# A cross attention in slots: the spread moved behind the weighing, the first sum folded, and units projected one slot later

**Profiler page.** The page is one execution under the profiler, slowest core; times in us unless marked ns, Lnnn a source line. Parts: engine busy times, 40 slices in busy tenths (PEclk is TensorE's granted clock), DMA queues, the critical chain, the costliest instruction groups (busy, mean ns, idle before and its releaser), DMA issues. The chain is left out here.

```text
span 1665.7 us, 26077 instructions
## 1 busy us (share of the span) xinstructions
PE 1489.6 (89%) x8332; PEld 854.5 (51%) x8332; DVE 1285.2 (77%) x2581; ACT 1029.1 (62%) x2439; POOL 1144.7 (69%) x1065
## 2 busy tenths in 40 slices
PE   6598697757789999999899999999999999999897
PEld 5477365433544555455455555545545555554454
DVE  7876577879578778788877878887887887878755
ACT  3364474843377767666767766676766666666452
POOL 2363471112559789988888998888998888887542
PEclk9799798979899999999999999999999999999899
DMA  3000831020000001000000100000000000000010
GB/s 101 1 3 2 297 109 39 1 73 0 32 2 13 14 1 41 13 1 1 1 1 1 41 1 1 1 0 1 14 28 1 1 1 1 1 1 1 10 49 26
DMA packets 30944, 38.48 MB, mean 23 GB/s; under 512 B 4948, under 2 KB 26456, under 8 KB 30808
## 3 DMA queue, kind: packets, MB, share of 16 engines
q1 hardware_dynamic: 30808, 36.82, 6.9%
HBM read 35.76 MB, written 1.05 MB: 22 GB/s over the span
## 5 line engine op out<-in xcount | busy, mean ns | idle before, releaser
L2166 POOL TENSOR_TENSOR stream_acc<-stream_acc,stream_weights 128x512 f32<-128x512 f32 (+1 forms) x404 | 527.8, 1306 | 80.9 <-ACT stream_weights L2059 59.9
L1988 PE MATMUL stream_banks<-stream_weights,stream_v 128*128 128x512 f32 (+1 forms) x876 | 453.7, 602 | 0.0
L2238 DVE TENSOR_TENSOR stream_most<-stream_most,stream_banks 128x512 f32<-128x512 f32 (+1 forms) x416 | 284.2, 683 | 167.5 <-ACT stream_weights L2053 151.0
L2053 ACT COPY stream_weights<-stream_banks 128x512 f32<-128x512 f32 (+1 forms) x438 | 255.9, 585 | 248.8 <-PE stream_banks L1956 235.3
L2059 ACT ACTIVATE stream_weights<-stream_weights 128x512 f32<-128x512 f32 (+1 forms) x438 | 277.8, 635 | 57.1 <-DVE stream_weights L2224 54.0
L2224 DVE TENSOR_TENSOR stream_weights<-stream_weights,stream_banks 128x512 f32<-128x512 f32 (+1 forms) x438 | 296.2, 679 | 2.0 <-PE stream_banks L1977 0.7
L1956 PE MATMUL stream_banks<-stream_q_t_hi,stream_k_t_hi 128*128 128x512 bf16 (+1 forms) x480 | 182.1, 379 | 13.2 <-DVE stream_most L2238 12.3
L1956 PE MATMUL stream_banks<-stream_q_t_hi,stream_k_t_lo 128*128 128x512 bf16 (+1 forms) x480 | 181.9, 379 | 0.0
L1956 PE MATMUL stream_banks<-stream_q_t_lo,stream_k_t_hi 128*128 128x512 bf16 (+1 forms) x480 | 181.8, 379 | 0.0
L2173 POOL TENSOR_TENSOR stream_by_cos<-stream_by_cos,stream_by_sin 128x256 f32<-128x256 f32 x192 | 135.0, 724 | 66.3 <-DVE stream_by_sin L2280 65.8
L1988 PEld LDWEIGHTS stream_banks<-stream_weights,stream_v 128*128 128x128 f32 (+1 forms) x876 | 141.6, 190 | 28.4 <-issue 5.3
(11 more groups left out here) (443 smaller groups left out, 3087.6 us busy)
## 6 DMA issues: line engine op xcount, KB each, us to landing
memory_raw_t<-in_ctx_t SPq DMA_DIRECT2D x4, 1601.0 KB, 9.0
memory_raw<-in_ctx SPq DMA_DIRECT2D x4, 1536.0 KB
row_ctx_t<-in_ctx_t SPq DMA_DIRECT2D x6, 512.0 KB, 3.8
early_raw<-in_L_xattn_Wq SPq DMA_DIRECT2D x4, 512.0 KB, 3.9
early_raw<-in_L_xattn_Wo SPq DMA_DIRECT2D x4, 512.0 KB, 3.8
row_ctx_t<-in_ctx_t SPq DMA_DIRECT2D x1, 1601.0 KB, 6.9
moe_raw_up<-in_L_ffn_wi SPq DMA_DIRECT2D x6, 256.0 KB, 4.9
model_x<-in_x SPq DMA_DIRECT2D x1, 1024.0 KB, 5.4
```

The lines of the kernel that those rows point to most:

```text
L1988: nc.tensor.matmul(ps[:, 2 + n, :], v[0:r, g % 2, t, :], room(step)[0:r], start=(t == 0), stop=(t == KT - 1)).then_inc(weighed, 1)
L2053: nc.scalar.copy(room(step)[0:r], ps[0:r, step % 2, :]).then_inc(copied, 1)
L2166: nc.gpsimd.tensor_tensor(acc[0:r, h % 2, :], acc[0:r, h % 2, :], room(step)[0:r], ALU.add).then_inc(acc_ready, 1)
L2238: nc.vector.tensor_tensor(most[0:r], most[0:r], ps[0:r, step % 2, :], ALU.max).then_inc(maxed, 1)
```

**Timings so far.**

| | before |
|---|---|
| median of 3 executions | 1666.85 us (1666.79 to 1671.85) |
| the profiled execution | 1667.46 us, span 1665.7 us |
| PE busy in the span | 1489.6 us (89%) |
| DVE busy | 1285.2 us (77%) |
| ACT busy | 1029.1 us (62%) |
| POOL busy | 1144.7 us (69%) |

**Reference program.**

```python
q = _rms_norm((draft_hidden @ Wq.T).reshape(bsz, draft_len, H, HD), q_norm_w).transpose(0, 2, 1, 3)
kv_in = jnp.concatenate([context_hidden, draft_hidden], axis=1)
k = _rms_norm((kv_in @ Wk.T).reshape(bsz, total_len, KVH, HD), k_norm_w).transpose(0, 2, 1, 3)
v = (kv_in @ Wv.T).reshape(bsz, total_len, KVH, HD).transpose(0, 2, 1, 3)
q = _rope(q, draft_position_ids)
k = _rope(k, full_position_ids)
scores = jnp.einsum('bhqd,bhkd->bhqk', q, jnp.repeat(k, N_REP, axis=1)) * SCALE
probs = jax.nn.softmax(scores, axis=-1)
attn = jnp.einsum('bhqk,bhkd->bhqd', probs, jnp.repeat(v, N_REP, axis=1))
return attn.transpose(0, 2, 1, 3).reshape(bsz, draft_len, H * HD) @ Wo.T
```

**Change tried.** Units are projected one slot later (AHEAD is 26 in place of 27). The slots in which a unit is turned and in which GpSimd adds up and normalises are the same as before in absolute number, so the turn now falls in the one slot of five that has no projection; the second part of a key unit is rotated in the unit's slot 5 in place of 6, again the same absolute slot as before. The first part's squares, values and rotation, and the second part's squares and values, come one absolute slot later than before. On TensorE the spread is issued behind the weighing of its slot. On GpSimd the first sum of a half adds the first two steps' exponentials, where before the first was copied and the second added to it; a room whose contents are a half's first step is therefore free only when the second has been added.

```diff
-AHEAD = 27
+AHEAD = 26
...
 def turn_of(u):
 
-    return start_of(u) + 2 * EVERY + (EVERY if u < UNITS else 0)
+    return start_of(u) + 2 * EVERY - 1 + (EVERY if u < UNITS else 0)
...
-        def maxima(step):
+        def after_first(step):
 
             return step - step // STEPS
...
                 def sum_up(h):
                     wait_bank6("sum", h)
                     if h < LAST:
-                        pe.wait_ge(acc_ready, STEPS * (h + 1))
+                        pe.wait_ge(acc_ready, after_first(STEPS * (h + 1) - 1))
...
                     else:
-                        pe.wait_ge(acc_ready, STEPS * h + REST)
+                        pe.wait_ge(acc_ready, after_first(STEPS * h + REST - 1))
...
                     for h in pass_at(slot, FLAT_LATE):
                         turn_top(h)
-                    for h in pass_at(slot, SPREAD_LATE):
-                        spread(h)
                     for u in turns_in(slot):
                         turn(u)
...
                     if 0 <= slot - WEIGH < ALL:
                         weigh(slot - WEIGH)
+                    for h in pass_at(slot, SPREAD_LATE):
+                        spread(h)
...
                     if step >= ROOMS:
                         ac.wait_ge(weighed, step - ROOMS + 1)
-                        ac.wait_ge(acc_ready, step - ROOMS + 1)
+                        ac.wait_ge(acc_ready, after_first(step - ROOMS + (1 if (step - ROOMS) % STEPS == 0 else 0)))
...
+                    if t == 0:
+                        return
                     gp.wait_ge(p_ready, step + 1)
-                    if t == 0:
+                    if t == 1:
                         if h >= 2:
                             gp.wait_ge(sum_ready, h - 1)
-                        nc.gpsimd.tensor_copy(acc[:, h % 2, :], room(step)).then_inc(acc_ready, 1)
+                        nc.gpsimd.tensor_tensor(acc[:, h % 2, :], room(step - 1), room(step), ALU.add).then_inc(acc_ready, 1)
                     else:
-                        gp.wait_ge(acc_ready, step)
+                        gp.wait_ge(acc_ready, after_first(step - 1))
                         nc.gpsimd.tensor_tensor(acc[0:r, h % 2, :], acc[0:r, h % 2, :], room(step)[0:r], ALU.add).then_inc(acc_ready, 1)
...
+                    for u in units_at(slot, 6):
+                        add_up(u)
                     for u in units_at(slot, 7):
-                        add_up(u)
-                    for u in units_at(slot, 8):
                         normalise(u)
...
-                    for u in units_at(slot, 6):
+                    for u in units_at(slot, 5):
                         if unit(u)[1] >= QT:
                             rotate(u, 1)
```

More of the change, by code:

```diff
@@ L1951, in score @@
                     elif step >= 2:
-                        pe.wait_ge(maxed, maxima(step - 2))
+                        pe.wait_ge(maxed, after_first(step - 2))
                     else:
@@ L1960, in turn_most @@
                 def turn_most(h):
-                    pe.wait_ge(maxed, maxima(STEPS * (h + 1) - 1))
+                    pe.wait_ge(maxed, after_first(STEPS * (h + 1) - 1))
                     wait_bank6("tops", h)
@@ L2236, in keep_most @@
                     else:
-                        ve.wait_ge(maxed, maxima(step - 1))
+                        ve.wait_ge(maxed, after_first(step - 1))
                         nc.vector.tensor_tensor(most[0:r], most[0:r], ps[0:r, step % 2, :], ALU.max).then_inc(maxed, 1)
```

**Predicted.** TensorE was taken to set the time in the cross attention. From 1666.9 us, less 8 (spread), 1 (restarts) and 5 (other waits), plus 2 (later second rotations, earlier turn), the forecast was 1655 us, range 1645 to 1664.

**Effect.** About level: a run takes 0.37% less time than it did.

The changed kernel takes 1663.56 us (median of 11 executions, 1657.7 to 1666.95), the kernel before 1668.55 us (median of 11, 1666.19 to 1671.85). The ratio is 0.9963, with a 95% interval of 0.9949 to 0.9978: faster by 0.37%. The two medians lie 5.0 us apart, the means of the same executions 6.1 us. 1655 us was forecast, with a range of 1645 to 1664 us, so the median stands at the range's slow end, at less than half of the forecast gain of 12 us. The profiled execution took 1659.41 us (span 1657.6 us); it is one of the faster ones, so its 8.1 us against the profiled execution of before are more than the medians show.

A forecast was written before the change was run, and what follows sets the result against it.

The forecast's parts named there:

- restarts: TensorE in the cross attention: about 1 us of pipeline restarts was to go along with the idle time before the spread.
- The bound: Cross attention: TensorE sets the time, with work in all but some 20 of 900 us; its columns stay as they are.
- Term 1: TensorE's idle time before the spread, released by VectorE's last lowering: 8 of 10.1 us were to go.
- Term 2: TensorE's other idle time, before scores (5.6 us), turns (3.8) and sums (2.6): 5 us back as slots even out.
- Term 3: ScalarE squares, takes values and casts the turned unit in one slot; second rotations about 1 us later: 2 us charged.
- the rival: GpSimd normalises too late for the earlier turn; a third of 96 turns wait 0.6 us more: 1675 us; slower: 0.08.
- The fold as mere slack: Folded first sum on GpSimd: saves a 0.61 us copy a half, 20 us in all, but off the path.

**Why the direction was right and the gain less than half of the forecast.**

The forecast was 12 us: 8 from the wait before the spread and 1 of restarts with it, 5 from the other waits of TensorE, less 2 for the units' tighter chain. Measured were 5.0 us by the medians (1668.55 to 1663.56), 6.1 us by the means. The second layer's cross attention runs through 16 groups, each one batch row and key head. Eight of them are quiet here, and six long: 1, 3, 5, 7, 9 and 11, in which the rotation angles, sines and last tables of the next batch row are computed beside the group's own steps.

**The bound, TensorE in the cross attention: right for half of it.** The forecast took TensorE to set the time everywhere. In the eight quiet groups it counts as idle for 0.3 us in 67, and a group takes 67.8 us before and 67.1 us after. In the six long ones the next batch row's arithmetic sets part of the time: with that arithmetic shrunk to 8 columns in the kernel before, they fall from 436.7 us together to 412.3 us.

**The main cause of the measured outcome.** The quiet groups keep what they win, 5.6 us in all in the traces; the six long ones win the wait before the spread and lose that and more elsewhere (436.7 to 439.4 us). With the next batch row's arithmetic shrunk to 8 columns on VectorE, ScalarE and GpSimd, the same change is worth 10.8 us by the medians (1642.82 to 1632.02 us) and 10.4 us by the means, and the long groups win 3.1 us instead of losing 2.6. So in the full kernel this arithmetic takes back 4 to 6 us by the means and the medians, two fifths to a half of what the change is worth without it. It was shrunk on the three engines at once, so their shares are not shown.

**Term 1, 8 of the spread's 10.1 us go: right as a wait, wrong as a gain.** The line of the spread in the changed kernel, whole span, and what ended the idle time before it:

```profile
  DVE stream_weights L2226: 0.9, 1
```

The 10.1 us became 0.9 us. With the spread alone moved the kernel took 1658.11 us (ratio 0.9935, 0.9915 to 0.9955), so taken by itself the term was not too large. Two things failed in it. First, where the wait lay: 8.0 of the 10.1 us stood in the six long groups, 0.2 us in each quiet one, and in the changed kernel the long groups lost it again to other waits. The quiet groups won more than their rows of idle time had, since a matmul's duration covers part of a wait: 0.39 us between a score's last matmul and the spread counted as 0.23 us idle. With the spread alone moved, the eight won 3.7 us, where 1.9 us had counted as idle before the spread. The forecast's 1 us of restarts, for which it named no row, is the term for this, and it was too small. Second, the adding up: the units' shift alone wins 0.5 us in each quiet group, the spread alone 0.5 us, both together 0.7 us, because in the slots around the spread they fill the same wait. Over eight groups that is some 2 us (an estimate from these three numbers).

**Term 2, 5 us back from the other waits: wrong in sign.** This is the step that failed most. From 600 to 1500 us the waits of scores, turns, maxima's turns and sums came to 12.6 us before (5.6, 3.8, 0.6 and 2.6) and to 19.5 us in the changed kernel, counting of the scores only what is put down to VectorE (8.2, 8.1, 3.0 and 0.2). They were read as what uneven slots cost; the slots did even out as forecast (1.51 and 2.60 us became 2.16 and 1.95), but the two together take 4.11 us either way, and these waits were not in the quiet groups at all. All of them lay in the long groups, where TensorE waits for VectorE or GpSimd, and evening out TensorE's slots does not help that.

**The sines are where it shows best.** The timeline of the changed kernel in group 5, a long one, start and duration in us; the block is ScalarE's, and the last rows are what it ends:

```profile
819.79 1.28 ACT L1629 ACT_TABLE_LOAD   x1
...
821.08 1.01 ACT L1629 ACTIVATE early_sin<-early_angle 128x960 f32<-128x960 f32 x1
...
821.99 0.99 ACT L1630 ACTIVATE cross_turns<-early_angle 128x960 f32<-128x960 f32 x1
...
823.01 1.10 ACT L1631 ACTIVATE early_angle<-cross_turns,model_half_pi 128x960 f32<-128x960 f32 x1
824.02 0.56 ACT L2053 COPY stream_weights<-stream_banks 128x512 f32<-128x512 f32 x1
824.60 1.28 ACT L2059 ACT_TABLE_LOAD   x1
824.61 0.69 DVE L2240 TENSOR_TENSOR stream_most<-stream_most,stream_banks 128x512 f32<-128x512 f32 x1 [3.31 <-ACT stream_weights L2053]
...
825.58 0.38 PE L1956 MATMUL stream_banks<-stream_q_t_lo,stream_k_t_hi 128*128 128x512 bf16 x1 [2.27 <-DVE stream_most L2240]
...
826.43 0.57 ACT L2095 CAST stream_q_t_hi<-stream_banks 128x512 bf16<-128x512 f32 x1
...
828.37 0.66 PE L1964 MATMUL stream_banks<-model_ident,stream_most 128*128 128x128 f32 x4 [1.53 <-DVE stream_most L2240]
```

From 819.79 to 824.02 us ScalarE copies no scores, so VectorE waits 3.31 us and TensorE 2.27 us (some 0.2 us of it is the score's first matmul, whose record is missing); a second table load keeps it back once more, and the turn of the maxima waits 1.53 us. The same place before the change, where the wait was 1.17 us and the turn of the maxima waited 0.31 us:

```profile
829.11 0.69 DVE L2238 TENSOR_TENSOR stream_most<-stream_most,stream_banks 128x512 f32<-128x512 f32 x1 [2.52 <-ACT stream_weights L2053]
...
829.85 0.41 PE L1956 MATMUL stream_banks<-stream_q_t_hi,stream_k_t_hi 128*65 128x512 bf16 x1 [1.17 <-DVE stream_most L2238]
...
834.05 0.66 PE L1964 MATMUL stream_banks<-model_ident,stream_most 128*128 128x128 f32 x4 [0.31 <-DVE stream_most L2238]
```

With the units a slot later the block meets other work of TensorE: from 819.0 to 829.3 us it is busy 6.50 of 10.3 us, before the change 9.45 of 11.0 us from 823.9 us. Over slots 163 to 165, before took 9.49 us, 2.13 more than the same slots of a batch row with the arithmetic shrunk (7.36); the changed kernel took 10.67 us, 3.96 more than its own 6.71. That is 1.8 us more here, and 1.7 and 2.7 us in the same slots of groups 1 and 9, the last with TensorE at half clock for 6.8 us. With the sines put a slot earlier these slots took 10.9 us in group 9 and 11.6 and 11.8 us, with half clock, in groups 1 and 5; the kernel took 1662.41 us, so the old slot is no cure.

**Term 3, 2 us for the tighter chain, and the rival it came from.** The rival was that GpSimd normalises too late for the earlier turn. It happened, in part: from 600 to 1500 us the turns wait 8.1 us for it, 3.8 before. With the next batch row's arithmetic shrunk the changed kernel's turns wait for it not at all in that stretch (0.0 us):

```profile
L1941 PE MATMUL stream_banks<-model_ident,stream_normed 128*128 128x128 f32 x299 | 45.4, 273 | 0.0
```

The 2 us were thus too few for what all three engines took. The rival's 1675 us, the forecast and 32 turns that wait 0.6 us more, were too many: over the whole cross attention's long groups the turns wait 9.6 us for 3.8, and the quiet groups' turns never wait.

**The fold as mere slack: right within what the times resolve.** The whole change without it took 1661.17 us (ratio 0.9951, 0.9935 to 0.9968), with it 1663.56 us (0.9963, 0.9949 to 0.9978).

What stays open: whether the spread alone (1658.11 us) is faster than the whole change; the intervals of the two ratios (0.9915 to 0.9955 and 0.9949 to 0.9978) still meet. How the loss in group 1 (72.9 to 76.5 us; 75.6 us with the units' shift alone, 71.8 us with the spread alone) divides between VectorE's angles and GpSimd's turn wasn't tried.

**What to carry to other kernels.**

Split a stretch into its repeating periods before adding up its waits: a group of idle time that is 8 us in 900 may lie only in the periods where another engine sets the pace, and filling it there moves it to the next instruction. Two reorderings that fill the same wait are worth no more than the larger one there, not their sum. Before shifting a pipeline by a slot, list the rare long blocks on the other engines (table loads with sines, tables for the next batch) and look at what TensorE has to do in the slot that they will meet.

**What the runs showed of the hardware that was not expected.**

**A stall can be followed by half clock, and that costs again.** The kernel before kept the granted clock at 1.00 through the whole steady part of the cross attention, 443.5 to 1573.3 us. The changed kernel fell to 0.50, the lower of the two levels (1.2 for 2.4 GHz), in group 9, right behind the stall at the sines, in which TensorE was idle for 2.27 us. Busy time of each engine in four stretches, with the granted clock behind them:

```profile
core 0: us, PE busy (x) PEld busy (x) DVE busy (x) ACT busy (x) POOL busy (x), PEclk, DMA share, GB/s
1086.00:1096.00 10.00, 8.58 (x40) 4.52 (x42) 9.08 (x17) 6.92 (x21) 9.49 (x10) 1.00 0.01 2
1096.00:1104.70 8.70, 6.43 (x29) 3.18 (x29) 5.39 (x10) 8.52 (x19) 4.36 (x4) 1.00 0.00 0
1104.70:1111.50 6.80, 6.08 (x20) 2.93 (x18) 3.16 (x5) 3.41 (x7) 6.02 (x7) 0.50 0.00 0
1111.50:1121.00 9.50, 9.45 (x50) 5.08 (x50) 6.52 (x12) 6.85 (x22) 4.03 (x4) 1.00 0.00 0
```

Slots 283 to 287 there take 18.3 us, the same slots of group 5 (163 to 167) without the fall 16.2 us, so it cost 2.1 us of the long groups' +2.6. With the sines a slot earlier TensorE was idle for 3.06 and 3.19 us in groups 1 and 5, and the clock fell after both stalls, here group 5:

```profile
818.40:825.20 6.80, 3.61 (x17) 1.71 (x16) 2.86 (x5) 6.71 (x8) 2.23 (x2) 1.00 0.00 0
825.20:828.60 3.40, 3.18 (x9) 1.43 (x8) 2.72 (x5) 2.66 (x6) 3.00 (x3) 0.51 0.00 0
```

TensorE was busy 3.61 of the 6.80 us before it. Not every such stall is followed by a fall: in group 5 of the changed kernel TensorE was idle for the same 2.27 us, and the clock stayed. In group 0 the kernel without the fold, the one with the shift alone and the shrunk changed one fell for 3.4 us at 491 us, and the group took 51.7 us; the changed kernel's profiled execution did not fall there and took 50.1. Such falls may be why executions of the changed kernel spread over 9 us, those of before over 6; that is not shown, since one execution of each was profiled.

**VectorE and GpSimd can hold each other up.** The reduction of the angles reads two tensors from SBUF. Its line in the changed kernel, durations in ns as min/median/max, and one long case in group 1 with GpSimd's rows beside it:

```profile
L2358 DVE SCALAR_TENSOR_TENSOR early_angle<-cross_turns,early_angle x9: 1146/1176/3652, 514.6 to 1081.4; 128x960 f32<-128x960 f32 x9
...
521.12 3.65 DVE L2358 SCALAR_TENSOR_TENSOR early_angle<-cross_turns,early_angle 128x960 f32<-128x960 f32 x1
521.39 1.13 POOL L2175 TENSOR_TENSOR stream_by_cos<-stream_by_cos,stream_by_sin 128x192 f32<-128x192 f32 x2
...
522.49 1.26 POOL L2165 TENSOR_TENSOR stream_acc<-stream_weights 128x512 f32<-128x512 f32 x1
```

It took 3.65 us where its fastest took 1.15 us, while GpSimd ran three instructions and began a fourth; at the same place the changed kernel without the fold took 1.33 us. In the kernel before the longest was 1.75 us, and there the rows show it in both directions:

```profile
802.79 1.15 DVE L2356 SCALAR_TENSOR_TENSOR early_angle<-cross_turns,early_angle 128x960 f32<-128x960 f32 x1
...
805.76 1.74 DVE L2356 SCALAR_TENSOR_TENSOR early_angle<-cross_turns,early_angle 128x960 f32<-128x960 f32 x1
...
806.43 1.54 POOL L2163 COPY stream_acc<-stream_weights 128x512 f32<-128x512 f32 x1
```

The 1.15 us at 802.79 is no case without GpSimd: an addition that began 0.04 us later took 2.25 us, where it takes 1.27 us otherwise. The 1.74 us began with 0.72 us of such an addition still to run, and the copy that began 0.67 us into it took 1.54 us for its usual 0.61. So whichever began later took longer, by somewhat less than the overlap. The Trainium skill, page "SBUF — State Buffer", section "Who interferes with whom", says that a VectorE instruction with two SBUF inputs contends with a GpSimd instruction that reads SBUF. These rows agree. No run here took GpSimd's instructions away alone, so for the 3.65 us the cause is argued, not shown.
